# A transformer block on eight cores: the second token tiles' first feed-forward layer by seven block products, and a rearranged start

**Profile.** One profiled execution on the slowest core, in us unless ns is written; L12 is line 12 of the kernel. 1 busy time (PEld: TensorE's weight loads), 2 busy tenths in 40 slices (PEclk: granted clock), 3 DMA queues, 4 the chain that ended last, 5 costly groups with the idle time before them and its releaser, 6 DMA issues.

```text
span 2704.4 us, 42048 instructions; the slowest of 8 cores (2696.1 to 2704.4 us)
## 1 busy us (share of the span) xinstructions
PE 2575.0 (95%) x12430; PEld 1141.4 (42%) x12430; DVE 1676.4 (62%) x2194; ACT 1204.8 (45%) x1967; POOL 764.0 (28%) x605
## 2 busy tenths in 40 slices
PE   4999999999998999999999999999999989999999
PEld 1444444434443444444444444444444433444444
DVE  5677336847667767743676773385665767677323
ACT  3334334457776333433532533434676742253332
POOL 0156246200000104634632651650000020266113
PEclk8999999999999999999999999999999999999999
DMA  6795221201001158562177742223111103674323
GB/s 179 222 286 188 88 101 63 48 17 32 17 1 48 63 187 264 188 218 103 69 249 255 259 156 78 78 64 47 17 17 17 45 19 125 203 255 170 121 94 109
DMA packets 58069, 321.73 MB, mean 119 GB/s; under 512 B 6528, under 2 KB 6656, under 8 KB 25088
## 3 DMA queue, kind: packets, MB, share of 16 engines
q1 hardware_dynamic: 43648, 281.29, 31.6%
q0 software_dynamic: 14208, 37.75, 6.3%
HBM read 251.92 MB, written 83.89 MB: 124 GB/s over the span
## 4 chain that ended last, share of the span: by engine, by line
PE 77%; DVE 10%; issue 5%; POOL 3%; DMA 2%; ACT 1%; DVEq 0%; SPq 0%; POOLq 0%; ACTq 0%
PE ps L574 27%; PE ps L600 24%; PE ps L663 6%; PE ps L706 4%; PE ps L659 4%; PE ps L720 4%; POOL tC L1354 2%; DMA xn<-wall 2%; PE ps L630 2%; DVE wb L1071 2%; PE ps L523 1%; PE ps L737 1%; DVE tA L1303 1%; DVE xn L1032 1%; PE ps L480 1%
## 5 line engine op out<-in xcount | busy, mean ns | idle before, releaser
L574 PE MATMUL ps<-xn,wb 128*128 128x512 bf16 x4096 | 907.3, 382 | 20.5 <-DVE wb L1071 13.9
L600 PE MATMUL ps<-arena,wb 128*128 128x512 bf16 x3584 | 787.8, 379 | 4.9 <-DVE R L1131 4.9
L574 PEld LDWEIGHTS ps<-xn,wb 128*128 128x128 bf16 x4096 | 401.8, 98 | 524.7 <-issue 57.4
L873 ACT ACTIVATE arena<-ps,small 128x512 bf16<-128x512 f32 x512 | 349.6, 687 | 526.4 <-PE ps L574 526.0
L600 PEld LDWEIGHTS ps<-arena,wb 128*128 128x128 bf16 x3584 | 350.7, 98 | 440.7 <-issue 25.9
L1388 POOL TENSOR_TENSOR R<-R,pb 128x512 f32<-128x512 f32 x192 | 253.9, 1326 | 737.0 <-ACT pb L891 676.0
L1071 DVE SCALAR_TENSOR_TENSOR wb<-ps,oddc,xn 128x512 bf16<-128x512 f32 x504 | 341.6, 742 | 165.2 <-PE ps L523 94.4
L969 ACT ACTIVATE pb<-ps,negm 128x512 bf16<-128x512 f32 (+3 forms) x640 | 369.4, 622 | 127.8 <-PE ps L706 72.2
L1103 DVE TENSOR_TENSOR wb<-wb 128x1024 bf16<-128x1024 bf16 x256 | 213.7, 875 | 81.3 <-PE ps L600 76.4
L1114 DVE TENSOR_TENSOR arena<-arena 128x1024 bf16<-128x1024 bf16 x64 | 49.5, 773 | 343.6 <-ACT arena L873 343.6
L663 PE MATMUL ps<-xn,wb 128*128 128x512 bf16 x1024 | 252.6, 381 | 3.6 <-ACT arena L935 1.9
(11 more groups left out here) (108 smaller groups left out, 2304.4 us busy)
## 6 DMA issues: line engine op xcount, KB each, us to landing
xn<-wall SPq DMA_DIRECT2D x126, 1024.0 KB, 7.6
kept<-wb SPq DMA_DIRECT2D x64, 1024.0 KB, 10.0
wb<-kept SPq DMA_DIRECT2D x64, 1024.0 KB, 5.6
wb<-wall POOLq DMA_DIRECT2D x16, 1024.0 KB, 9.3
outT<-R POOLq DMA_DIRECT2D x24, 512.0 KB, 11.6
R<-xT SPq DMA_DIRECT2D x16, 512.0 KB, 13.9
R<-xT POOLq DMA_DIRECT2D x16, 512.0 KB, 18.2
outT<-R SPq DMA_DIRECT2D x16, 256.0 KB, 4.7
```

The costliest lines, as they stand in the source:

```text
L574: m = pe.matmul(ps[i][:, :], wt[:, cc * 512 + i * 128: cc * 512 + (i + 1) * 128], xsl(st, cc, t0 + nh * 512), start=(cc == 0), stop=(cc == ...
L600: m = pe.matmul(ps[b][:, :], wt[:, x % 2 * 512 + x // 2 * 128: x % 2 * 512 + x // 2 * 128 + 128], act_block(blk, x), start=(pos in (0, 1, ...
L873: act.activation(dst, ps[i][:, :], AF.Gelu, bias=b1c[:, hc:hc + 1]).then_inc(g["gelu"].sem, g["gelu"].up((f, ti, p, n, nh, i)))
```

**Starting point.**

- device time, median of 3: 2710.82 us (2709.82 to 2789.34)
- profiled execution: 2706.01 us, span of the slowest core 2704.4 us (cores 2696.1 to 2704.4 us)
- TensorE matmul busy: 2575.0 us, 95% of the span, 12430 matmuls
- VectorE busy: 1676.4 us, 62%
- ScalarE busy: 1204.8 us, 45%
- GpSimd busy: 764.0 us, 28%
- granted TensorE clock, mean of each core: 0.986 to 0.990 of full speed (0.987 on die 0)
- TensorE busy in the first of 40 slices (67.6 us): 4 tenths
- DMA: 321.73 MB, 119 GB/s on average

**Computes.**

```
x = x + 0.5 * ffn(layernorm(x), W1, b1, W2, b2, scale)
x = x + attention(layernorm(x), gamma, w_qkv, w_out)      # 8 heads of 128, causal, q and k from l2-normalised x
x = x + 0.5 * ffn(layernorm(x), W1, b1, W2, b2, scale)

def ffn(x, ...):                                           # H = 4096, D = 1024
    lt = x[:, 1:17, :]; even = lt[:, ::2, :]; odd = lt[:, 1::2, :]
    m1 = (even[:, :4, :, None] * odd[:, :4, None, :]).reshape(B, H, D)
    m2 = (even[:, 4:, :, None] * odd[:, 4:, None, :]).reshape(B, D, H)
    h = gelu(x @ (W1 + scale * m1).T + b1)
    return h @ (W2 + scale * m2).T + b2
```

**Change tried.** In the second tile of every feed-forward stage (ti = 1) six of the eight slabs of the first layer (slabs 2 and 3 of p = 0, all four of p = 1) are multiplied by seven half-size products in place of eight: a slab is split by channel halves and alternating 128-unit blocks, the tokens by blocks of 512. VectorE forms four sums of weights for each such slab and four sums of tokens for each tile; the products are summed partly in PSUM, partly through copies by ScalarE to the f32 buffers evt, which VectorE adds (join). The weight buffers are handed out by a longer list. Statistics of the next stage, which ran in p = 1 of the second tile, move to p = 0 (on the way from f2 to the next f1 their squares go through TensorE one by one, not first summed by GpSimd). At the program's start VectorE first normalises only the 16 low-rank tokens (tok), then the first block in two halves with the two halves of the first slab between them; TensorE goes through the first quad chunk by chunk, and GpSimd forms the token sums of block two.

```diff
-    if ti == 1 and p == 0:
-        return [(n, nh) for nh in range(2) for n in range(3)] + [(3, 0), (3, 1)]
+    if ti == 1:
+        return [(n, nh) for nh in range(2) for n in range(2)] if p == 0 else []
...
-RAW_POS = (0, 1, 2, 0, 1, 0, 2, 1)
-SUM_POS = {4: 2, 5: 1, 6: 0, 7: 2}
+SEVEN = {(0, 0): (), (0, 1): (), (1, 0): (2, 3), (1, 1): (0, 1, 2, 3)}
+PLACES = [("raw" if k == 0 else "sum", ti, p, n) for ti in range(2) for p in range(2) for n in range(8)
+          for k in range(2 if n >= 4 or n in SEVEN[ti, p] else 1)]
+PLACE_NO = {key: c for c, key in enumerate(PLACES)}
+assert len(PLACES) % 3 == 0
...
+L1_PRODUCTS = ((0, "M1"), (1, "M1"), (0, "M5"), (0, "M6"), (1, "M6"), (1, "M5"), (0, "M2"), (0, "M7"), (1, "M7"), (1, "M2"),
+               (0, "M4"), (1, "M4"), (0, "M3"), (1, "M3"))
+L1_FACTORS = {"M1": ("raw", 0, 0, "B", 0, 0), "M2": ("raw", 4, 0, "B", 4, 0), "M3": ("sum", 3, 0, "B", 4, 1),
+              "M4": ("raw", 4, 1, "T", 3, 0), "M5": ("sum", 1, 0, "T", 0, 0), "M6": ("sum", 0, 0, "T", 1, 0),
+              "M7": ("sum", 2, 0, "T", 2, 0)}
+L1_BANK = {"M1": (0, 3), "M6": (0, 3), "M7": (0, 3), "M4": (0, 3), "M2": (1, 4), "M5": (2, 7), "M3": (2, 7)}
+
...
             def turn_tokens(st, seq):
 
-                normed(pe, st, seq, 0, CC - 1)
-                bank_free(6)
+                first = (st, seq) == ("f1", 0)
+                if first:
+                    pe.wait_ge(g["tok"].sem, g["tok"].at(1))
+                else:
+                    normed(pe, st, seq, 0, CC - 1)
+                b = 5 if first else 6
+                bank_free(b)
                 for cc in range(CC):
-                    i = pe.transpose(p6b[0:16, cc * 128:(cc + 1) * 128], xsl(st, cc, 1, 16), ident[:, :])
+                    i = pe.transpose(ps[b][:, :].bitcast(BF16)[0:16, cc * 128:(cc + 1) * 128],
+                                     tok[:, cc * 16:(cc + 1) * 16] if first else xsl(st, cc, 1, 16), ident[:, :])
                 i.then_inc(g["tr_mm"].sem, g["tr_mm"].up((st, seq)))
-                freed[6] = ("lt_ev", (st, seq))
...
+            def seven(st, seq, ti, p, n):
+
+                f, t0 = (st, seq), ti * NT
+                wt, sums = wb[place("raw", st, seq, ti, p, n)], place("sum", st, seq, ti, p, n)
+                for pr, m in L1_PRODUCTS:
+                    kind, u, r, other, v, nh = L1_FACTORS[m]
+                    b = L1_BANK[m][pr]
+                    bank_free(b)
+                    if kind == "raw":
+                        weights(st, seq, ti, p, n, 0)
+                    else:
+                        pe.wait_ge(g["ssum"].sem, g["ssum"].at((f, ti, p, n, SUMS[u])))
+                    if other == "T":
+                        pe.wait_ge(g["xsum"].sem, g["xsum"].at((f, "T" + str(v + 1))))
+                    else:
+                        normed(pe, st, seq, t0 + nh * 512, CC - 1)
+                    for c in range(4):
+                        if kind == "raw":
+                            c0 = (u + c) * 512 + (2 * pr + r) * 128
+                            w = wt[:, c0:c0 + 128]
+                        else:
+                            c0 = c * 256 + pr * 128
+                            w = quarter(sums, u)[:, c0:c0 + 128]
+                        i = pe.matmul(ps[b][:, :], w, xt(v, c) if other == "T" else xsl(st, v + c, t0 + nh * 512),
+                                      start=(m in ("M1", "M2", "M5") and c == 0), stop=(c == 3),
+                                      skip_group_check=(m not in ("M1", "M2", "M5")))
+                    i.then_inc(g["l_mm"].sem, g["l_mm"].up((f, ti, p, n, pr, m)))
+                    row = 2 * pr
+                    freed[b] = {"M1": ("copy", (f, ti, p, n, pr, "M1")), "M6": ("copy", (f, ti, p, n, pr, "M6")),
+                                "M7": ("copy", (f, ti, p, n, pr, "M7")), "M4": ("gelu", (f, ti, p, n, 0, row + 1)),
+                                "M2": ("gelu", (f, ti, p, n, 0, row)), "M5": ("join", (f, ti, p, n, pr, "M5")),
+                                "M3": ("gelu", (f, ti, p, n, 1, row))}[m]
...
+                if ti == 1 and p == 0 and a[0] == "f1":
+                    if 36 <= slot < 44:
+                        ln_square(*a, slot - 36)
+                    if 50 <= slot < 58:
+                        ln_square(*b, slot - 50)
...
+                        for n in SEVEN[ti, p]:
+                            seven(st, seq, ti, p, n)
...
+                turn_tokens("f1", 0)
+                even_row((0, "f1", 0), 0)
                 for cc in range(CC):
                     ln_square("f1", 0, 512, cc)
-                turn_tokens("f1", 0)
-                even_row((0, "f1", 0), 0)
-                ln_mean("f1", 0, 512)
+
+            def first_quad(wt):
+                for cc in range(CC):
+                    if cc % 4 == 0:
+                        weights("f1", 0, 0, 0, 0, cc // 4)
+                    if cc == 4:
+                        ln_mean("f1", 0, 512)
+                    normed(pe, "f1", 0, 0, cc)
+                    for i in range(4):
+                        m = pe.matmul(ps[i][:, :], wt[:, cc * 512 + i * 128: cc * 512 + (i + 1) * 128],
+                                      xsl("f1", cc, 0), start=(cc == 0), stop=(cc == CC - 1))
+                        if cc == CC - 1:
+                            m.then_inc(g["h_mm"].sem, g["h_mm"].up((("f1", 0), 0, 0, 0, 0, i)))
+                            freed[i] = ("gelu", (("f1", 0), 0, 0, 0, 0, i))
+                for i in range(4):
+                    side("f1", 0, 0, 0, i)
...
+            def seven(f, ti, p, n, before):
+
+                def copy(pr, m):
+                    k = {"M1": 0, "M6": 2, "M7": 4}[m] + pr
+                    no = EV_NO[f, ti, p, 0, 0] + k
+                    if n == SEVEN[ti, p][0]:
+                        act.wait_ge(g["rap"].sem, g["rap"].at(EV_KEYS[no - NE]))
+                    else:
+                        act.wait_ge(g["join"].sem, g["join"].at((f, ti, p, n - 1, pr, {"M1": "M2", "M6": "M3", "M7": "M5"}[m])))
+                    act.wait_ge(g["l_mm"].sem, g["l_mm"].at((f, ti, p, n, pr, m)))
+                    act.copy(evt[no % NE][:, :], ps[L1_BANK[m][pr]][:, :]).then_inc(
+                        g["copy"].sem, g["copy"].up((f, ti, p, n, pr, m)))
+
+                def gelu(n, pr, m):
+                    nh, r = {"M2": (0, 0), "M4": (0, 1), "M3": (1, 0), "M5": (1, 1)}[m]
+                    i = 2 * pr + r
+                    hc = 8 * n + 4 * p + i
+                    if nh == 1 and pr == 0 and n >= 2:
+                        act.wait_ge(g["tsum"].sem, g["tsum"].at((f, ti, p, n - 2, "T4")))
+                    if m == "M4":
+                        act.wait_ge(g["l_mm"].sem, g["l_mm"].at((f, ti, p, n, pr, m)))
+                    else:
+                        act.wait_ge(g["join"].sem, g["join"].at((f, ti, p, n, pr, m)))
+                    src = evt[(EV_NO[f, ti, p, 0, 0] + 4 + pr) % NE] if m == "M5" else ps[L1_BANK[m][pr]]
+                    act.activation(h_place(n, nh, i), src[:, :], AF.Gelu, bias=b1c[:, hc:hc + 1]).then_inc(
+                        g["gelu"].sem, g["gelu"].up((f, ti, p, n, nh, i)))
+
+                if before is not None:
+                    gelu(before, 0, "M3")
+                copy(0, "M1")
+                if before is not None:
+                    gelu(before, 1, "M3")
+                copy(1, "M1")
+                copy(0, "M6")
+                copy(1, "M6")
+                copy(0, "M7")
+                copy(1, "M7")
+                gelu(n, 0, "M2")
+                gelu(n, 0, "M4")
+                gelu(n, 0, "M5")
+                gelu(n, 1, "M4")
+                gelu(n, 1, "M5")
+                gelu(n, 1, "M2")
+                if n == 3:
+                    gelu(n, 0, "M3")
+                    gelu(n, 1, "M3")
...
+            def token_sums(f):
+
+                st = f[0]
+                b11, b21, b12, b22 = (xsl(st, 4 * k, NT + nh * 512, 2048) for nh in range(2) for k in range(2))
+                t1, t2, t3, t4 = (xt(u, 0, 2048) for u in range(4))
+                for nh in range(2):
+                    normed(dve, *f, NT + nh * 512, CC - 1)
+                dve.wait_ge(g["wbt"].sem, g["wbt"].at(((f[1], st, 15), 1)))
+                dve.tensor_sub(t1, b12, b11).then_inc(g["xsum"].sem, g["xsum"].up((f, "T1")))
+                dve.tensor_sub(t3, b22, b12).then_inc(g["xsum"].sem, g["xsum"].up((f, "T3")))
+                dve.wait_ge(g["xsum"].sem, g["xsum"].at((f, "T3")))
+                dve.tensor_add(t2, t3, b11).then_inc(g["xsum"].sem, g["xsum"].up((f, "T2")))
+                dve.wait_ge(g["xsum"].sem, g["xsum"].at((f, "T2")))
+                dve.tensor_sub(t4, b21, t2).then_inc(g["xsum"].sem, g["xsum"].up((f, "T4")))
+
+            def join(f, ti, p, n, pr, m):
+
+                buf = {"M2": 0, "M3": 2, "M5": 4}[m] + pr
+                e = evt[(EV_NO[f, ti, p, 0, 0] + buf) % NE]
+                bank = ps[L1_BANK[m][pr]]
```

(136 more changed lines are left out.)

149 lines of the change are left out of this document (94 added, 55 removed).

**Effect.** New time over old: 0.9949, so faster.

| | before | after |
|---|---|---|
| device time, undisturbed runs | 2709.8 and 2710.8 us | 2694.9 and 2699.4 us |
| ratio of after to before, 95% interval | | 0.9949 (0.9925 to 0.9973) |
| span of the slowest core, profiled execution | 2704.4 us | 2693.4 us |
| TensorE matmul busy, matmuls | 2575.0 us, 12430 | 2544.8 us, 12252 |
| VectorE busy | 1676.4 us | 1871.9 us |

Runs in which the cores of a die were granted a lower clock are left out of the table; they occur with both kernels. The kernel is faster by half a per cent, 13 to 14 us.

The account below looks back on a forecast made before the run. TensorE was taken as the bound, busy for all 105 us of the second-tile stretch. Matmuls -42, waits +12, squares +3 and start -7 sum to -34 us: 2676 us, range 2658 to 2698.

Parts of the forecast that it names:

- The direction: Whole kernel: faster, with chances of 0.08 for over 2%, 0.89 for within 2% and 0.03 for slower.
- The matmuls' worth: First layers of the second tiles: 8 of 64 matmuls dropped per slab, 192 in all at 0.22 us, saving 42 us.
- 14 squares more: On the way from f2 to f1: 16 single squares for two summed ones add 14 matmuls, costing 3 us.
- the wait of TensorE for its helpers: Seven-product slabs: TensorE waits some 0.5 us per slab, 12 us over 24, most where GpSimd is busy alongside.
- no tie: Seven-product slab: the prediction claimed nearly a tie, VectorE's 12 us against 12.3 us of TensorE work.
- The prediction's rival: Seven-product slabs: VectorE sets the pace, over 14 us a slab, the 42 us lost, 2715 us; slower given 0.03.
- The start: Program's start: first quad ends some 8 us earlier; what later slabs' loads let through is put at 7 us gained.
- the second quad's begin: Program's start, kernel before: the second quad begins only at 60.9 us, held by VectorE.

**Why the prediction was wrong.**

- It forecast a gain of 34 us, 2676 us; the kernel gained 13 to 14 us, ratio 0.9949 (0.9925 to 0.9973), about four tenths of it, 2697.1 us, at the upper edge of the range. The direction was right. By the means of the cores' ends the gain was 12.4 us: 14.6 in the second tiles and 1.6 in the start, less 3.8 elsewhere.
- The matmuls' worth nearly held: 192 fewer at 0.216 us (a plain first layer of 256 takes 55.3 us) are 41.5 us, and 14 squares more cost 3 at the same pace, 38.5 in all. Where nothing else interferes, in the last second tile, the program gained 8.2 of 10.4 us. TensorE's busy time on the slowest core fell by 30.2 us only; part of the missing 8 is a slower pace behind a gap (2.4 us, below), the rest was not traced.
- The term that failed most is the wait of TensorE for its helpers, put at 12 us over 24 slabs. The second tiles gained 14.6 us in place of 38.5, so 24 us were lost. The step behind it was to cost VectorE's sums at one mean, 0.98 us, that mixed two states: of the 29 weight sums that it came from, the median took 0.69 us and the longest 1.78. Alone a 128x1024 bf16 sum takes 0.69 us, beside GpSimd's f32 additions up to 1.75. For a slab of six joins and eight sums that is 6 x 0.69 + 8 x 0.69 = 9.7 us against 12.3 us of matmuls, or 18 us at the worst: no tie, but ease in one place and the bottleneck in another. The prediction's rival, VectorE setting the pace under contention, came true for the two seven-product slabs at p = 0 (the first half of the hidden units) in the second token tile of f1, the first feed-forward stage of each sequence, beside which the change had put the next stage's GpSimd sums.
- **Main cause of the lost gain:** GpSimd's additions slowing VectorE's sums in the second tile's p = 0 of both f1 stages. There the first layer grew from 55.3 to 59.2 and 59.7 us with 16 matmuls less. With 22 of the 28 additions of each stage cut to 32 of 512 columns it took 53.8 us, 11.3 us less over the two, and the kernel 2682.4 us. Additions of the same kind put beside four other slabs, with nothing waiting for them, lengthened those from 48.9 to 57.3 us. The Trainium skill, page "SBUF — State Buffer", section "Who interferes with whom", says that a VectorE instruction with two SBUF inputs contends with a GpSimd instruction that reads SBUF; the trace agrees, 0.69 us against 1.75, and the joins, with one input in PSUM, stayed at 0.69.
- Not foreseen: in f2, the second feed-forward stage, of sequence 0 ScalarE computes one step of the next statistics between the gelus of two seven-product slabs, 4.1 us with two table loads of 1.28 us. TensorE waited 4.71 us there; in the window around it the mean granted clock was 0.94 of full, so part of it at 1.2 GHz, and the 160 matmuls behind the gap took 37.1 us for 34.7. With the step moved to the second layer that first layer fell from 56.2 to 49.5 us. Together with the moved squares this had eaten the whole gain of that tile (218.0 us before, 218.2 after). The Trainium skill, page "ScalarE: Activation LUTs", section "What ACT_TABLE_LOAD costs", gives 2.66 us for a switch, with a drain; here the load began 0.02 us after the gelu in front of it had ended and the next activation 1.30 us after the load's start, and the measurement decides.
- About 6 us of the 24 (24 less 11.3 and 6.7) are not accounted for by a run. Read in the traces, but not tried, are small waits: one of 1.4 to 1.7 us in each f1 stage for a copy that stands behind GpSimd's last sum of squares, and some of 0.3 to 0.5 us at the edges of stages.
- The start, put at 7 us, gave 1.6. The prediction expected the first quad (the program's first 32 matmuls) to end some 8 us earlier. It began 8.1 us earlier but ended 2.0 us earlier (55.7 to 53.7 us, means), since its second half waits for the second half of the first slab, which VectorE finished only 1.8 us sooner (46.0 for 47.8). VectorE was itself slowed: beside GpSimd's sums of block two, which the change had put there, five of its eight normalising products (f32, both inputs in SBUF) took 0.97 to 1.16 us for 0.69. And the broadcast that slab 1 needs had moved behind that quad, so that slab's first half was made at 53.6 us, later than the 52.1 of before. With the broadcast in the middle of the quad the second tile began 4.9 us earlier, 6.5 us ahead of the kernel before. That is the forecast's size but not its way: the quad still ended only 3.2 us earlier than before. The prediction had also read 60.9 us as the second quad's begin, held by VectorE; four of its matmuls had run by 56.0, and the slab half that the others needed had waited for its load.
- Left open: 3.8 us elsewhere, 2.1 of it in the attention of sequence 1 (439.8 to 441.9 us) and 1.9 in the first slabs of sequence 1 (61.7 to 63.6 us). The other kernels show the first too (1.8 to 2.5 us), of the second 0.5 to 1.0; two executions of the same code differ by 1.7 us in all, and no cause was tested.

**What to carry to other kernels.**

Price a helper's operation in the state that it will run in: a mean over the program can mix an engine alone with one beside a neighbour, and here the two differ by a factor of 2.5. When work moves to free an engine, look at what it lands beside, and at what now stands in front of whom in each in-order queue. A matmul saved is worth its pace only where, slab by slab, the slowest helper still fits under what is left.

**What the runs showed of the hardware.**

- VectorE's sums of two bf16 SBUF tiles, 128x1024, took 0.69 us alone and up to 1.75 us beside GpSimd's f32 additions (1.47 us each with the added load); VectorE's additions with one f32 operand in PSUM took 0.69 us in both. Its f32 products of two SBUF tiles, 128x512, took 0.69 us in the start before and 0.97 to 1.16 beside GpSimd's sums after.
- A gap of 4.7 us on TensorE cost more than itself: the 160 matmuls behind it ran at 0.232 us each for 0.217, 2.4 us more, and the window's granted clock was 0.94, for 1.00 without the gap.
